# Tokenizer of a vision kernel: per-pixel means behind the second scores on TensorE, first keys multiplied earlier on VectorE, output product moved up

## The edit

TensorE runs `mean` of the next tile directly behind the second half of the scores, with the query product `q_mm` now ahead of those scores, and so ahead of the third spread and the second key-value chunk; before, it ran behind both. The output product is issued ahead of the fourth key-value chunk (`n` = 3) instead of behind it. VectorE scales the query before it scales the scores, and multiplies the first key chunk before the third value product instead of behind it and the shift of the scores. No instruction is added or left out.

```diff
@@ VectorE, one turn t
             va_mul(t - 3, 1)
             if first:
                 normalise_first(0)
+            q_scale(t - 1)
             scale_scores(t - 2)
-            q_scale(t - 1)
             scores_max(t - 2)
+            qk_mul(t - 1, 0)
             va_mul(t - 3, 2)
             shift_scores(t - 2)
-            qk_mul(t - 1, 0)
             if first:
                 bias_parts(False)
             qk_mul(t - 1, 1)
@@ TensorE, one turn t
             kv(t - 1, 1)
-            mean(t - 1)
             kv(t - 1, 2)
             if t == TILES + 2:
                 delta_first(0)
             spread(t - 3, 3)
+            out_mm(t - 4)
             kv(t - 1, 3)
-            out_mm(t - 4)
...
             kv(t - 1, 7)
             spread(t - 2, 1)
             kv(t, 0)
+            q_mm(t)
             scores(t - 1, 1)
-            q_mm(t)
+            mean(t)
             spread(t - 2, 2)
```

## The program it belongs to

```python
# x: (32, 64, 64, 64) float32, STRIDE 4, HEADS 8, so 256 tokens per image of 16 pixels each
reduce_feats = x.mean((3, 5)).reshape(b, c, hw).transpose(0, 2, 1)
unf = x.transpose(0, 1, 2, 4, 3, 5).reshape(b, c, hw, n).transpose(0, 2, 3, 1)
q = _ln(reduce_feats, ln_q_w, ln_q_b) @ Wq.T
kv = _ln(unf, ln_kv_w, ln_kv_b) @ Wkv.T
attn = jax.nn.softmax(jnp.einsum('bhpd,bhpnd->bhpn', q * scale, k), axis=-1)
aggre = jnp.einsum('bhpn,bhpnd->bhpd', attn, v)
return reduce_feats + aggre @ proj_w.T + proj_b
```

## The kernel as it stood

| what | value |
|---|---|
| time, median of 3 runs (lowest to highest) | 683.71 us (680.47 to 684.0) |
| profiled execution: its own time / span | 683.8 us / 682.0 us |
| busy, whole span: PE, DVE, ACT, POOL | 91%, 80%, 68%, 68% |
| 60 us of the tokenizer (120 to 180 us): PE, DVE, ACT, POOL busy | 59.99, 54.74, 45.53, 52.52 us |
| granted TensorE clock there | 1.00 |

### One profiled run, no edit

How to read it: one execution, slowest core, us unless ns; L and a number is a source line. 1 busy time by engine, 2 the same in 40 slices (tenths; PEclk the granted TensorE clock), 3 DMA queues, 4 the chain that set the end, 5 groups by cost and what they waited for, 6 DMA issues and landing times.

```text
span 682.0 us, 16806 instructions
## 1 busy us (share of the span) xinstructions
PE 621.7 (91%) x5402; PEld 337.1 (49%) x5402; DVE 547.9 (80%) x991; ACT 461.0 (68%) x934; POOL 460.6 (68%) x451
## 2 busy tenths in 40 slices
PE   3999999999999999986799999975799999999994
PEld 2223333333333333322466566644588778887883
DVE  3589999999999999987579899988578777777772
ACT  3887777777777877743588888864256566566552
POOL 5857988889888988556604566677546555565655
PEclk9999999999999999998899999997799999999997
DMA  8342222333333330000269731112212221211110
GB/s 304 117 166 106 97 104 109 124 124 125 125 124 124 125 124 19 1 13 0 46 104 176 173 113 37 36 47 77 68 42 56 57 53 48 56 49 52 49 26 1
DMA packets 49213, 57.94 MB, mean 85 GB/s; under 512 B 31934, under 2 KB 44710, under 8 KB 46906
## 3 DMA queue, kind: packets, MB, share of 16 engines
q1 hardware_dynamic: 43738, 48.02, 23.9%
q0 software_dynamic: 5120, 6.99, 3.2%
q10 hardware_dynamic: 288, 2.10, 0.8%
HBM read 50.03 MB, written 10.28 MB: 88 GB/s over the span
## 4 chain that ended last, share of the span: by engine, by line
PE 38%; DVE 5%; issue 4%; ACT 2%; ACTq 1%; another core or an unknown queue 1%; POOL 0%; DMA 0%; DVEq 0%; POOLq 0%
PE s_logits L2038 11%; PE s_delta L2020 3%; PE s_proj L2020 3%; PE s_ln L2045 2%; PE s_proj L1658 2%; PE s_logits L1752 2%; PE s_delta L1680 2%; PE s_proj L1668 1%; DVE x_px L1479 1%; PE s_ln L2025 1%; PE s_proj L2025 1%; PE s_proj L1693 1%; PE s_proj L1692 1%; PE s_ln L1730 1%; PE s_ln L1639 1%
## 5 line engine op out<-in xcount | busy, mean ns | idle before, releaser
L2058 POOL DMA_INDIRECT out<-orow,m_rows x96 | 108.4, 1130 | 83.8 <-ACT orow L1996 63.7
L819 PE MATMUL s_proj<-x_px,w_kv 64*64 64x512 f32 x256 | 131.2, 605 | 0.0
L816 PE MATMUL s_proj<-x_px,w_kv 64*64 64x512 f32 x256 | 130.5, 602 | 0.5 <-DVE vec L235 0.3
L2038 PE MATMUL s_logits<-m_xsT,m_w_cur 128*64 128x128 f32 x1344 | 93.7, 281 | 9.2 <-issue 8.8
L1930 DVE TENSOR_TENSOR m_xs<-m_rows 128x768 f32<-128x768 f32 x96 | 91.4, 953 | 8.8 <-ACT m_rows L1973 5.1
L1200 POOL DMA_INDIRECT rows_by_group<-r_pay,r_slot_i x64 | 67.4, 1053 | 42.9 <-issue 9.8
L482 POOL TENSOR_TENSOR half_px<-x_px 128x1024 f32<-128x1024 f32 x30 | 71.3, 2378 | 34.5 <-DMA x_px<-in_x 34.5
L503 POOL TENSOR_TENSOR pre<-va 128x1024 f32<-128x1024 f32 x32 | 76.1, 2379 | 26.3 <-DVE va L601 24.6
L585 DVE TENSOR_TENSOR qk<-s_proj,q 128x512 f32<-128x512 f32 x128 | 85.5, 679 | 8.6 <-PE s_proj L819 6.4
L2038 PEld LDWEIGHTS s_logits<-m_xsT,m_w_cur 128*64 128x64 f32 x1344 | 76.6, 139 | 22.2 <-issue 22.1
L601 DVE TENSOR_TENSOR va<-b_a,v_sb 128x1024 f32<-128x1024 f32 x64 | 78.1, 1220 | 7.8 <-PE b_a L836 7.8
(11 more groups left out here) (306 smaller groups left out, 1730.4 us busy)
## 6 DMA issues: line engine op xcount, KB each, us to landing
x_px<-in_x SPq DMA_DIRECT2D x15, 2048.0 KB, 7.8
m_rows<-rows_by_group SPq DMA_DIRECT2D x96, 72.0 KB
wt<-in_w2T SPq DMA_DIRECT2D x8, 512.0 KB
rows_by_group<-rows_by_group SPq DMA_DIRECT2D x1, 2286.0 KB
x_px<-in_x ACTq DMA_DIRECT2D x2, 1024.0 KB, 6.2
out<-orow,m_rows POOLq DMA_INDIRECT x96, 2.2
rows_by_group<-r_pay,r_slot_i POOLq DMA_INDIRECT x64
wt<-in_w2T SPq DMA_DIRECT2D x2, 256.0 KB
```

The costliest lines, as they stand in the source:

```text
L816: mm(b_k[i][LO, :], w_kv[LO, 0, LO], px(t, j, LO), start=True, stop=True)
L819: mm(b_k[i][HI, :], w_kv[HI, 0, HI], px(t, j, HI), start=True, stop=True).then_inc(done["kv_product"], 1)
L2038: t = mm(ob[(j + 1) % 2][C * h:C * h + C, 0:P], w_cur[:, i + h, u, :], xsT[:, i + h, u, :], start=u == 0, stop=u == KT - 1)
L2058: nc.gpsimd.indirect_dma_start(out_d, bass.IndirectOffsetOnAxis(ap=rows[:, i, ID0:ID0 + 1].bitcast(I32), axis=0), orow[:, i, :], None, bou ...
```

## On the chip

Slower: a run takes 2.5% more time than it did.

| | kernel before | kernel after |
|---|---|---|
| time, median (lowest to highest) | 682.65 us (676.91 to 684.0) | 699.04 us (695.87 to 702.49) |
| ratio, 95% interval | | 1.0247 [1.0216, 1.0277] |
| span of the profiled execution | 682.0 us | 700.2 us |
| first and last record of the square sums (L871) | 24.3 and 294.0 us | 25.3 and 310.0 us |
| one turn, from means to means | 18.16 us | 19.22 us |

The change made the kernel slower by 2.5%, about 16.4 us. Of the 18.2 us between the two spans, 16.0 lie ahead of the last square sums, so in the tokenizer. The other 2.2 us lie behind it in these single executions, where the granted TensorE clock was 0.94 (310 to 700 us) against 0.96 before (294 to 682 us); whether this explains them is not shown. The granted clock was 1.00 in the tokenizer in both.

A forecast was written before the change was run, and what follows sets the result against it. It took TensorE's list order to set the tokenizer's turn of about 18.2 us. A loss of 13 x 0.9 + 0.5, about 12 us, led to 695.5 us, 10 to 90% range 687 to 701 us.

The forecast's parts named there:

- The gaps around the means save about 0.3 us of TensorE per turn: Tokenizer, TensorE: means behind the same-shaped second scores lose one entry and one exit gap, saving about 0.3 us a tile.
- The late spread delays the value product by 1.6 us, and the square of the means with it: Third spread behind the means: third value product starts near 160.6 instead of 159.02 us, square ends near 164.1 us.
- The output product then stands for 1.2 us, on thirteen tiles: TensorE reaches the moved-up output product near 163.0 us and waits about 1.2 us for ScalarE's square; thirteen tiles.
- This wait is what lengthens the turn, by 0.9 us net: The output product's wait, net of the 0.3 us saved on TensorE, makes each turn about 0.9 us longer.
- TensorE's order alone sets the turn, so without the wait the time would be 679 us: TensorE's list order sets the 18.2 us turn; without the output product's wait, 0.3 us saved on 15 tiles leaves about 679 us.
- The sum, 12 us: Total loss: 13 tiles at 0.9 us plus 0.5 us for the first turns, about 12 us.

## Review

### Why the forecast hit the time, and which of its steps missed

**The main cause.** With the means directly behind the second scores TensorE's third spread comes 1.7 us later: its last pass started 2.46 us after the last pass of the tile's first chunk (155.79 to 158.25 us), and now starts 4.18 us after it (163.28 to 167.46 us). VectorE runs its list in order, and its third value product now stands 0.71 us a turn for that spread, with the shift of the scores behind it. By this the list from the scaling of the scores to the end of the addition of the output product takes 8.62 us instead of 8.00 (139.31 to 147.31 us in a turn of the kernel before), and TensorE's square sums, which write the bank that the addition reads, start only 0.15 us after its end. A turn takes 19.22 us instead of 18.16, and the kernel 699.04 us instead of 682.65. With nothing changed but the shift taken ahead of that value product, the list took 7.82 us, the turn fell to 18.40 us and the kernel to 684.65 us: 0.82 of the 1.06 us lost per turn came back by this one order.

**Where the rest lies.** A turn has two stretches for TensorE: from the square sums to the second scores, and from there to the next square sums. The first took 8.88 us before (147.45 to 156.33) and takes 9.32 us after (154.93 to 164.25), since the query's product, two passes of 0.21 us, moved into it. The second should have become shorter by as much and by the gaps saved, from 9.28 us; it is 9.90 us after, and 9.08 us with the shift first. It could not shrink by more, because VectorE's list fills it: 1.13 us pass from the second scores to their scaling, then the list, then 0.15 us for the hand-over. That makes 9.28 us with the list of 8.00 us and 9.90 us with that of 8.62. So the 1.06 us are 0.62 us of VectorE's list and 0.44 us of the query's product, which the second stretch could not give back.

In the kernel before, too, VectorE's addition let the square sums start. Its rows, of VectorE and then of TensorE:

```profile
139.31 0.70 DVE L622 TENSOR_TENSOR b_s<-b_s,rkv 128x512 f32<-128x512 f32 x1 [0.63 <-PE b_s L846]
...
146.89 0.42 DVE L697 TENSOR_TENSOR h<-b_x,h 128x256 f32<-128x256 f32 x1
```
```profile
147.45 1.92 PE L871 MATMUL b_x<-x_sq,msel 128*32 128x512 f32 x16
...
155.79 0.59 PE L816 MATMUL s_proj<-x_px,w_kv 64*64 64x512 f32 x1
...
156.33 1.06 PE L846 MATMUL b_s<-qk,sel 128*32 128x512 f32 x8
```

From the fourth tile on the square sums began 0.147 us after the addition's end, in the kernel before and after as with the shift first, where the profile lists 0.57 us of waiting for it. So this is the time of the hand-over and not room to spare. TensorE was held for little: its last pass ahead of the square sums started 0.55 us before them in the kernel before and 0.61 us in the kernel after, against 0.52 us where, with the shift first, the addition was taken ahead of the fourth value product and no longer held them. In that run the turn was 18.15 us, the old one, with TensorE's first scores waiting for VectorE's softmax weights instead.

**Point by point.**

- *The gaps around the means save about 0.3 us of TensorE per turn.* Right in size: from the last pass of a tile's first chunk to the third chunk TensorE took 5.76 us before (155.79 to 161.55) and 5.45 us after (163.28 to 168.73). The gap comes where quarter-array products and 32-column products meet. The Trainium skill, "TensorEngine Tiling (Array Packing)", section "Tiling Modes", says that a change of tiling mode drains TensorE; the trace agrees, with 0.88 us from scores to means of one shape (two passes of 0.43 us) and 1.00 us from scores to a quarter-array product (156.65 to 157.65 us), both in the kernel after.
- *The late spread delays the value product by 1.6 us, and the square of the means with it.* Right: from the last pass of the tile's first chunk to the third value product it was 3.23 us before (155.79 to 159.02) and is 4.84 us after (163.28 to 168.12), 1.61 us more. The square of the means ended 6.72 us after that pass before (155.79 to 162.51) and 8.34 us after (144.06 to 152.40), 1.62 us more.
- *The output product then stands for 1.2 us, on thirteen tiles.* Right as a wait: 1.14 us, thirteen times.
- *This wait is what lengthens the turn, by 0.9 us net.* The size was near, 1.06 us, but the step missed. With the output product put back behind the fourth chunk the wait was gone and the turn still 19.22 us (696.79 us in all), since the square sums then waited 0.51 us for VectorE. The forecast followed the late spread along ScalarE alone and left out the second way, through VectorE's own list, and it is the end of this one that lets the square sums start. That the size came near is luck in part: the two ways happen to be nearly of one length, and the 0.44 us that the moved query product costs in such a turn was no term of the forecast.
- *TensorE's order alone sets the turn, so without the wait the time would be 679 us.* Missed. Without it, with the shift taken ahead of the third value product, the kernel took 684.65 us, 1.0051 [1.0012, 1.0089] of the kernel before: the saved gaps were worth nothing, as VectorE's list had no room for them, and the square sums waited 0.57 us a turn for it.
- *The sum, 12 us.* Too small against 16.4 us. From the fourth tile's square sums to the last ones the loss was 12.79 us (217.86 to 230.65 us, twelve turns). The turns ahead of these, counted with 0.5 us, brought more: 2.3 us from the first square sums to the fourth (50.51 to 52.78 us), and 1.0 us up to the first, which in the eight profiled kernels began anywhere from 23.1 to 25.7 us. Over the whole tokenizer it was 16.0 us by the last square sums.

**Not shown.** No run took the wait out of VectorE's list and left ScalarE's way late, so how much of the 1.06 us that way alone would cost stays open. An estimate: TensorE, let go by the output product, was held by VectorE for only about 0.09 us more (0.61 against 0.52 us, as above), so most of the 1.06 us. No run moved the query product alone; its 0.44 us are read from the two stretches. The 2.2 us between the two profiled executions behind the tokenizer stay open too.

### What to carry to other kernels

An engine that is busy for 59.99 of 60 us need not be the only one that sets its pace: look at the instruction that releases its next one, and compare the distance between the two with the distance where a wait is listed. Here VectorE was done 0.147 us ahead of TensorE's square sums, which is what the hand-over takes, so 0.3 us saved on TensorE had nowhere to go, and a producer moved back by one block made two consumers late at once. Before moving an instruction on an engine that runs in order, follow its result along every list that it heads, not only to the first wait; if taking away the longest wait gives nothing back, a second way of the same length is there.

### What the runs showed of the hardware

A product on two of TensorE's four 64x64 quarters lets the other two run ahead. In the kernel with the first key product put back behind the shift, the output product started at 175.50 us beside the first pass of a chunk's products on the other two quarters, at 175.49 us; the chunk's products on the two quarters taken came 0.44 us behind, at 175.93 us, and stayed behind until the last at 177.22 us, ahead of the square sums, which use the whole array. So such a product cost its 0.43 us only where all quarters had to meet again, and the start of a chunk's earliest row was no measure of the chunk.

From the end of VectorE's addition to the start of the square sums that waited for it 0.147 us passed, in the kernel with the shift first, and as much from the end of the softmax weights to the first scores that waited for them, in the kernel with the shift first and the addition ahead of the fourth value product.
